# Expert, value and output products as column tiles in plain fp32 instead of split-weight products, with a re-cut tail, in a four-layer graph and expert kernel

**Profile.** How to read it: one execution, slowest core, us unless ns; L and a number is a source line. 1 busy time by engine, 2 the same in 40 slices (tenths; PEclk the granted TensorE clock), 3 DMA queues, 4 the chain that set the end, 5 groups by cost and what they waited for, 6 DMA issues and landing times.

```text
span 958.5 us, 13208 instructions
## 1 busy us (share of the span) xinstructions
PE 921.8 (96%) x4762; PEld 689.3 (72%) x4762; DVE 808.9 (84%) x626; ACT 594.1 (62%) x496; POOL 144.2 (15%) x208
## 2 busy tenths in 40 slices
PE   8889898999999999999999999999999999999995
PEld 8889654678666866686668666866786678767752
DVE  6874845879989998999899989998999899889964
ACT  1121264677777776777668766876686768676740
POOL 3670002102001100110011001100210020001100
PEclk9979898999999999999999999999999999999977
DMA  9999952798999999999999999999999999999500
GB/s 282 328 276 248 296 198 92 286 334 317 409 361 373 343 393 370 376 351 389 352 383 367 380 343 383 376 383 348 356 400 377 353 358 397 380 358 354 209 1 16
DMA packets 120506, 308.94 MB, mean 322 GB/s; under 512 B 10768, under 2 KB 47824, under 8 KB 120480
## 3 DMA queue, kind: packets, MB, share of 16 engines
q1 hardware_dynamic: 103328, 295.33, 85.4%
q10 hardware_dynamic: 13248, 12.59, 5.1%
q0 software_dynamic: 3904, 0.68, 0.5%
HBM read 307.80 MB, written 0.39 MB: 322 GB/s over the span
## 4 chain that ended last, share of the span: by engine, by line
PE 84%; DVE 6%; DMA 3%; POOL 3%; issue 2%; ACTq 1%; ACT 1%; POOLq 0%; DVEq 0%
PE bank L1492 48%; PE bank L1507 25%; PE bank L1343 3%; DVE w_lo L1102 2%; DMA ring<-in_L_gnn_wv_dram 2%; PE bank L1516 1%; PE bank L1467 1%; POOL ring L631 1%; POOL ring L630 1%; DMA ring<-in_L_gnn_wq_dram 1%; PE bank L1477 1%; PE bank L1336 1%; ACTq L694 1%; PE bank L1301 1%; PE bank L1624 1%
## 5 line engine op out<-in xcount | busy, mean ns | idle before, releaser
L1102 DVE TENSOR_TENSOR w_lo<-ring,w_hi 128x2048 fp32r<-128x2048 f32 (+3 forms) x288 | 593.0, 2093 | 73.1 <-ACT w_hi L761 72.4
L761 ACT CAST w_hi<-ring 128x2048 fp32r<-128x2048 f32 (+3 forms) x288 | 495.5, 1738 | 207.6 <-PE bank L1492 132.2
L1492 PE MATMUL bank<-w_hi,x_hi 128*96 128x512 f32 (+1 forms) x768 | 194.0, 374 | 0.0
L1492 PE MATMUL bank<-w_hi,x_lo 128*96 128x512 f32 (+1 forms) x768 | 191.1, 371 | 0.0
L1492 PE MATMUL bank<-w_lo,x_hi 128*96 128x512 f32 (+1 forms) x768 | 190.5, 370 | 0.0
L1492 PEld LDWEIGHTS bank<-w_hi,x_lo 128*96 128x96 f32 x768 | 123.6, 162 | 36.6 <-issue 0.2
L1492 PEld LDWEIGHTS bank<-w_lo,x_hi 128*96 128x96 f32 x768 | 123.2, 162 | 36.6
L1492 PEld LDWEIGHTS bank<-w_hi,x_hi 128*96 128x96 f32 x768 | 119.6, 162 | 37.3 <-issue 5.0
L1507 PE MATMUL bank<-w_hi,h_hi 128*96 128x512 f32 (+1 forms) x340 | 94.2, 395 | 0.0
L1507 PE MATMUL bank<-w_hi,h_lo 128*96 128x512 f32 (+1 forms) x340 | 93.7, 394 | 0.0
L1507 PE MATMUL bank<-w_lo,h_hi 128*96 128x512 f32 (+1 forms) x340 | 93.6, 394 | 0.0
(11 more groups left out here) (219 smaller groups left out, 642.1 us busy)
## 6 DMA issues: line engine op xcount, KB each, us to landing
ring<-in_L_ffn_W_dram SPq DMA_DIRECT2D x144, 1024.0 KB, 8.4
ring<-in_L_ffn_Wg_dram SPq DMA_DIRECT2D x64, 1024.0 KB, 6.3
ring<-in_L_ffn_Wg_dram SPq DMA_DIRECT2D x32, 688.0 KB, 8.3
ring<-in_L_ffn_W_dram SPq DMA_DIRECT2D x32, 688.0 KB, 4.4
ring<-in_L_gnn_wo_dram SPq DMA_DIRECT2D x2, 2048.0 KB, 17.7
arena<-in_L_ffn_rhs_dram SPq DMA_DIRECT2D x8, 512.0 KB, 9.4
ring<-in_L_gnn_W_dram SPq DMA_DIRECT2D x32, 128.0 KB, 6.7
ring<-in_L_ffn_W_dram SPq DMA_DIRECT2D x8, 512.0 KB, 8.2
```

The costliest lines, as they stand in the source:

```text
L761: nc.scalar.copy(hi, raw).then_inc(s_hi, 1)
L1102: nc.vector.tensor_tensor(lo, raw, hi.bitcast(F32), ALU.subtract).then_inc(s_lo, 1)
L1492: last = nc.tensor.matmul((gate_banks, up_banks)[kind][hb][0:N, 0:w], xp[:, k, :], part[:, i, hb * w:(hb + 1) * w], start=False, stop=(par ...
```

**Old kernel.**

| what | value |
|---|---|
| median of 3 runs | 963.0 us (962.85 to 965.15) |
| the profiled execution's own time | 960.21 us |
| its span | 958.5 us |
| busy in the span | PE 96%, DVE 84%, ACT 62%, POOL 15% |
| DMA | 308.94 MB, mean 322 GB/s over the span |
| granted PE clock | full in nearly all of the 40 slices from the 6th on, lower in the last two |

**Task.**

```python
def reference(x, src, dst, edge_type, ...):
    x = x + gnn0(layernorm(x))     # attention over 16 heads; six 1024x1024 weights, then v2 and out @ wo.T
    x = x + moe(layernorm(x))
    x = x + gcn(layernorm(x))      # normalised adjacency times (x @ W.T + b)
    x = x + int8(layernorm(x))     # rows and columns scaled to +-127, rounded, multiplied, scaled back

def moe(xs):                       # 8 experts, D = 1024, H = 2736, all fp32
    we = softmax over the two largest distances to the centroids, zero elsewhere   # 96 x 8
    out = 0
    for e in range(8):
        h = silu(xs @ Wg[e] + bg[e]) * (xs @ W1[e] + b1[e])
        out = out + we[:, e:e + 1] * (h @ W2[e] + b2[e])
    return out
```

**Patch.**

1. **Expert matmuls.** The split is gone: no `w_hi`, `w_lo`, `x_hi`, `x_lo`, `h_hi`, `h_lo`, none of ACT's casts or DVE's subtractions. PE multiplies the raw weights in plain fp32, the raw buffers are RAW = 12, and PE waits for the DMA itself. Each matmul takes 32 rows of `x` as its stationary operand and a quarter of the columns (256 in groups 0 and 1; 256, 128, 128, 176 in group 2) as its moving one. Four column quarters (regions) by three row blocks are 12 matmuls per 128-row piece; `tile_place` spreads them over the four 32-column places of the array (block b of region r goes to place b, but to the spare place 3 where r = b), and `column_tiles` issues them in three waves of four different places.
2. **Places in `h_row`.** The hidden rows now have 128 rows, some of them at the spare place; the routing weights are laid out to match (`weD`), the transposes have 128 rows, and hT is copied in two halves by ACT and DVE.
3. **Value and output products** the same way (`tiled_rows`, 96 matmuls each), after which ACT and DVE copy three 32x256 blocks from the spare place to their rows. The warm-up matmuls at the start go.
4. **Second-layer weights** of the head and the first expert units lie in other buffers (`PLACES`, `unit_view`; units 4 to 7 wait for the value product).
5. **Tail.** Three 32x256 copies ahead of each of the two residual adds, the GCN product in fp32 column tiles straight from `wt`, `keep_clock`: 10 constant 128x128 matmuls ahead of `z` and 34 between the GCN and the int8 product. Quantisation by halves, ACT making the bf16; the int8 product in pieces of 512, 256 and 256 columns with three output DMAs.
6. PE's expert loop is written out in the program instead of being a `Fori`.

```diff
-    SLOTS, SLOT, RAW = 8, HC * D, 9
+    SLOTS, SLOT, RAW = 8, HC * D, 12
+    BLOCK, BLOCKS, SPARE = 32, 3, 3
+    REGION_CHUNKS = [(2, 2, 2, 2), (2, 2, 2, 2), (2, 1, 1, 2)]
...
+        def tile_place(r, b):
+            return SPARE if r == b else b
...
+        def column_tiles():
+            queues = [[(r, b) for r in range(REGIONS) for b in range(BLOCKS) if tile_place(r, b) == place]
+                      for place in range(4)]
+            return [q[i] for i in range(3) for q in queues]
...
@@ SP
-                sp.wait_ge(s_unit, unit_number(t, j) - RAW + 1)
+                sp.wait_ge(s_unit, FREED + unit_number(t, j) - RAW + 1)
...
@@ ACT
-            take_product(LIV, 0)
-            take_product(LIV, 1)
+            act.wait_ge(s_o, 2 * LIV + 2)
+            for r in range(BLOCKS):
+                b, cut = region(r)
+                nc.scalar.copy(b[tile_rows(r), cut], b[tile_rows(SPARE), cut]).then_inc(s_v2, 1)
...
-            def split(e, s, j):
-                nc.scalar.copy(hi, raw).then_inc(s_hi, 1)
...
+            def first_columns(t, dst):
                 act.wait_ge(s_tr, t + 1)
+                nc.scalar.copy(dst[:, 0:HC, :], hT_banks[0][:, :].rearrange("p (k n) -> p k n", n=P)).then_inc(s_hT0, 1)
...
@@ DVE
-            def split(e, s, j):
-                nc.vector.tensor_tensor(lo, raw, hi.bitcast(F32), ALU.subtract).then_inc(s_lo, 1)
...
+                for r, regions in enumerate(((0,), (1,), (2, 3))):
+                    last = nc.vector.scalar_tensor_tensor(row, up_banks[regions[0] // 2][:, at_:at_ + w],
+                                                          weD[:, r, bass.ds(e + s // NG, 1)], row, ALU.mult, ALU.mult)
                 last.then_inc(s_hrow, 1)
...
+            for r in range(2):
+                b, cut = region(r)
+                nc.vector.tensor_copy(b[tile_rows(r), cut], b[tile_rows(SPARE), cut]).then_inc(s_acc0, 1)
...
@@ PE
+        def keep_clock(n):
+            for _ in range(n):
+                nc.tensor.matmul(gate_banks[1][:, 0:P], ident[:, :], ones[:, :], start=True, stop=True)
...
+            def wide(e, s, j):
+                kind, g = j // 4, s % NG
+                pe.wait_ge(s_raw[raw_slot(e, s, j)], raw_loaded(e, s, j))
+                part = unit_view(e, s, j)
+                for i in range(2):
+                    k = 2 * (j % 4) + i
+                    for r, blk in column_tiles():
+                        first, w = region_start(g, r), region_width(g, r)
+                        at_ = first - bank_start(g, r // 2)
+                        last = nc.tensor.matmul((gate_banks, up_banks)[kind][r // 2][tile_rows(tile_place(r, blk)), at_:at_ + w],
+                                                aT[:, k, tile_rows(blk)], part[:, i, first:first + w], start=False,
+                                                stop=(k == KD - 1 and closes(r, blk)))
                 last.then_inc(s_unit, 1)
...
-            with pe.Fori(0, NE - 1) as e:
+            for e in range(NE - 1):
                 for s_ in range(1, NG + 1):
                     pe_step(e, s_)
```

More of the change, by code:

```diff
@@ L543, in _ @@
                 load_next(NE - 1, NG, j)
[L544 to L547, removed]
+            for i, (_, first, w) in enumerate(OUT_PIECES):
+                sp.wait_ge(s_res, i + 1)
+                sp.dma_start(out[:, first:first + w], res[:, first:first + w]).then_inc(s_out, 16)
+            sp.wait_ge(s_out, 16 * len(OUT_PIECES))
         @block.gpsimd
@@ L771, in silu_step @@
             def silu_step(t, g):
-                w = group_width(g) // 2
-                act.wait_ge(s_unit, first_unit(t) + 4)
+                act.wait_ge(s_unit, FREED + first_unit(t) + 4)
                 for hb in range(2):
-                    last = nc.scalar.activation(h_row[0:N, hb * w:(hb + 1) * w], gate_banks[hb][0:N, 0:w], ACT.Silu)
+                    first, w = bank_start(g, hb), bank_width(g, hb)
+                    last = nc.scalar.activation(h_row[:, first:first + w], gate_banks[hb][:, 0:w], ACT.Silu)
                 last.then_inc(s_silu, 1)
-            def h_high(t, g, dst):
+            def first_columns(t, dst):
                 act.wait_ge(s_tr, t + 1)
[L782 to L791, removed]
+                nc.scalar.copy(dst[:, 0:HC, :], hT_banks[0][:, :].rearrange("p (k n) -> p k n", n=P)).then_inc(s_hT0, 1)
             act.wait_ge(s_braw, BIAS_LOADS)
@@ L1430, in _ @@
                         wait_transposed(pe, 2 * m + hf)
+                    if m == LIV and hf == 0:
+                        continue
                     if m == LIV:
-                        linear_rows(product(2 * m + hf), hf, weights(m), linT)
+                        tiled_rows(m, linT)
                     else:
@@ L1459, in _ @@
             pe.wait_ge(s_sd, S_PV + 2)
-            for hf in range(2):
-                linear_rows(product(2 * LO + hf), hf, weights(LO), outT)
-            def multiply(b, x_parts, w_parts, start, stop):
-                for i, (xp, wp) in enumerate(((0, 0), (1, 0), (0, 1))):
-                    last = nc.tensor.matmul(b, x_parts[xp], w_parts[wp], start=(start and i == 0),
-                                            stop=(stop and i == 2))
-                return last
+            tiled_rows(LO, outT)
@@ new lines, in down @@
+                short = g == NG - 1 and j == 11
+                for unit in () if short else (10, 11) if g == NG - 1 and j == 10 else (j,):
+                    pe.wait_ge(s_raw[raw_slot(e, s, unit)], raw_loaded(e, s, unit))
+                part = unit_view(e, s, j)
+                for i, c in enumerate(down_chunks(g, j - 8)):
+                    at_ = c - GROUPS[g][0]
+                    rows = slice(0, CW[c])
+                    for r, blk in column_tiles():
+                        b, cut = region(r)
+                        slot = tile_place(chunk_region(g, at_), blk)
+                        last = nc.tensor.matmul(b[tile_rows(tile_place(r, blk)), cut], h[rows, at_, tile_rows(slot)],
+                                                part[rows, i, r * WIDE:(r + 1) * WIDE], start=False,
+                                                stop=(end and c == FC - 1 and closes(r, blk)))
@@ L1618, in _ @@
                 last.then_inc(s_t, 1)
-            wait_x_stage(pe, "q")
             pe.wait_ge(s_rq, 4 * NE + 1)
-            for hf in range(2):
-                b = product(O_INT8 + hf)
+            product(O_INT8)
+            product(O_INT8 + 1)
+            for i, (b, first, w) in enumerate(OUT_PIECES):
                 for k in range(KD):
-                    last = nc.tensor.matmul(b[0:N, :], qT[:, k, :], rhs_q[:, k, hf * HALF:(hf + 1) * HALF],
+                    if i == 0 and k % HC == 0:
+                        wait_taken(pe, ("q", k // HC))
+                    last = nc.tensor.matmul(b[0:N, 0:w], qT[:, k, :], rhs_q[:, k, first:first + w],
                                             start=(k == 0), stop=(k == KD - 1))
```

430 lines of the change are left out of this document (199 added, 231 removed).

**After the run.** New time over old: 0.971, so faster.

The changed kernel takes 934.6 us (median of 4 runs, 932.8 to 935.4) against 962.9 for the kernel before, measured beside it: a ratio of 0.971, 95% interval 0.967 to 0.975. The forecast was 925 with a range of 908 to 980. A second measurement gave 934.6 (5 runs) and 0.972 (0.970 to 0.975). The profiled execution has 932.78 us and a span of 931.1, so the span fell by 27.4 us where 37.7 were forecast.

What follows compares the result with a forecast made beforehand. The prediction took PE to bound the kernel, before and after. Profiled execution 960.2 - 28.3 (loop) - 4.4 (step 0) - 5 (tail), head 0, gave 922.5; the median lies 2.8 above: 925 us, range 908 to 980.

Steps and rivals of the forecast that it cites:

- PE per expert: PE's work in one expert's three steps: 90.0 us against 93.68, at 0.216 us per wave's record.
- Rival C: Expert wide and down products: column places don't hide their weight loads, 0.048 us more per record, 1,080 us; chance 0.11.
- -28.3 us over 7.67 experts: The expert loop: -3.7 us of PE time per expert, taken over 7.67 experts.
- Rival D: Written-out expert loop: PE's code comes too slowly, 10 packets or 9.7 us per expert, about 977 us or more; chance 0.10.
- The DMA floor: One expert's loads: 34.8 MB need about 87 us, 3 us under the new PE time.
- PE stays the bound, by little: Expert loop: PE's new time stays about 3 us above what the DMA engines need.
- Rival B: Expert loop: DMA engines are the bound already, so it stays at 93.7 us per expert, about 954 us; chance 0.19.
- Head and step 0: Value and output products at the start: 0, between -2 and +3; the first expert step: -4.4 us, 24.7 instead of 29.2.
- Tail: After the expert loop: `z`, GCN and int8 gain by the full clock, less added copies; -5 us.

Runs made afterwards that it cites:

- half-load run: Changed kernel, but from step 1 on only the first of each wide unit's two 128-row pieces is loaded anew; 924.8 us (one run).

**Why the prediction was right, and where it was off.**

*PE per expert*: right. The record's 0.216 us came out as 20.86 / 96 = 0.2173, four places truly side by side; wide 20.86 (20.7), down 10.36 (10.37), group 2 15.5 (15.1), transposes 1.06 for eight (0.92), PE's sum 89.94 (90.0). The expert's 91.2 us lie inside the 88.5 to 92.5 that the forecast had set itself. Rival C with its loads that don't hide is out.

The Trainium skill ("TensorE: Matmul & The Clock Gate", Part 3, measured speedup) has 2.38 for three column tiles. Four places at 0.2173 us beside 0.216 alone give 3.98 of 4 here: the measurement decides against reading that figure as a loss in a long stream.

*The loop*: the step that failed is "-28.3 us over 7.67 experts". It took PE's work for the loop's time, as though only a DMA engine's share of code could cost something. Measured: -19.8. The six experts of the last rows have 0.95 us of waits each and PE 90.28 us of work, 1.23 above 90.0; times 7.67 that is 9.4 us, and the step missed 8.5. The runs put the waits down to code: each ends just after a code packet has arrived, with the weights long there; they vanish with emptier DMA engines, don't answer to fewer buffers, grow with a jump, shrink when the code is used evenly.

*Rival D*: the mechanism was there, its price was wrong. I had worked out 10 packets per expert, where 14 came, added 9.7 us for them to one engine's share and got 977. In fact the 14 packets hide beside the full-width products, and PE waits where its demand runs at a packet per 5.0 us and they come every 6.2. As a loop the same code does cost more than the change gains.

*The DMA floor*: "about 87, 3 us under the new PE time" was too low by 3. The loads alone take 90.5 us, 89.2 with the GCN loads off SP's queue. It didn't decide this result, but "PE stays the bound, by little" held by the lead, not by 3 us: that was luck, as the lead was shrinking.

*Rival B* is out: the loop went from 93.68 to 91.2 us per expert at a DMA share that stayed near 1.

*Head and step 0*: forecast 0 and -4.4, measured -3.9 together, but by two errors that cancel. Step 0's wide product starts 2.1 us earlier (156.44 against 158.55), and the step takes 27.4 us, not 24.7: its first half needs 12.8 us instead of 10.4, at a granted clock of 0.82 (0.50 in the first 3.6 us), after PE had stood 5.3 us ahead of the transposes.

*Tail*: forecast -5, measured -3.6. The clock's gain was there (0.50 to 0.88 in `z`, 0.57 to 1.00 in int8), less in `z` (2.06 us, not 1.7), as the constant matmuls ahead of it run at the low clock themselves at first, 3.75 us for 20 records, and end only at 901.2. `z` so starts 7.1 us after the last down unit, 6.1 in the run without them. Rows of the changed kernel:

```profile
901.20:903.30 2.10, 2.10 (x20) 2.01 (x23) 0.56 (x1) 0.00 (x1) 0.00 (x0) 0.88 0.00 0
...
923.60:927.30 3.70, 3.69 (x28) 2.87 (x28) 1.49 (x3) 0.48 (x1) 0.00 (x0) 1.00 0.00 0
```

What stays open: why the packets come every 6.2 us and no faster while the DMA engines are full. The profile shows neither when PE asks for one nor how far ahead; that they queue in the DMA engines is argued from the half-load run alone, where they come down to 3.7 us apart.

**What to carry to other kernels.**

Products with few result rows can fill the array in plain fp32 if each wave goes to four different 32-column places, and then beat three split products, without ACT's and DVE's work. But small matmuls are code: count instructions per microsecond, product by product, once the DMA engines are full, and mix narrow with wide work. Where two bounds lie within a few per cent, measure the second one by leaving out the first before counting on its slack.

**What the runs showed that I had not expected.**

- A jump back over a body of some 3,430 instructions costs PE 4.3 to 5.4 us each time, and leaves it at a granted clock of 0.50 for the transposes behind it; a body of some 1,000 had cost none that shows.
- Four small loads hold SP's queue for 7.62 us.
- With a third of PE's products the granted clock in the loop falls to 0.78, so that leaving work out does not leave the rest at its speed.
- Feeding one place at a time costs 46% of a piece's time, not 300%.
